# Gates, step sizes and two seams of a one-core decoder kernel are put in another order

### Which function is being tuned?

```python
def _layernorm(x, axis=-1, eps=1e-05):
    m = jnp.mean(x, axis=axis, keepdims=True)
    v = jnp.var(x, axis=axis, keepdims=True)
    return (x - m) / jnp.sqrt(v + eps)
...
# second sublayer: gates, then decay and attention
pre = GATE_SOFT_CAP * jnp.tanh(pre / GATE_SOFT_CAP)
...
log_fg = jax.nn.log_sigmoid(f_pre)
lf_cs = jnp.cumsum(log_fg, axis=-1)
lf = jnp.concatenate([jnp.zeros_like(lf_cs[..., :1]), lf_cs], axis=-1)
log_d = lf[..., 1:, None] - lf[..., None, 1:] + i_pre[..., None, :]
...
m = jnp.max(log_d, axis=-1, keepdims=True)
d_mat = jnp.exp(log_d - m)
scores = jnp.einsum('bhtd,bhsd->bhts', q, k) * (1.0 / np.sqrt(DH))
s_mat = scores * d_mat
denom = jnp.maximum(jnp.abs(jnp.sum(s_mat, axis=-1, keepdims=True)), jnp.exp(-m)) + BACKEND_EPS
return jnp.einsum('bhts,bhsd->bhtd', s_mat, v) / denom
...
# seventh sublayer, behind a convolution: step size dt, B and C from x_conv, 16 states for each of 256 channels
dt = jax.nn.sigmoid(dt_low @ W_dt + b_dt) * (DT_MAX - DT_MIN) + DT_MIN
...
def step(h, inp):
    dt_t, B_t, C_t, x_t = inp
    dA = jnp.exp(dt_t[:, :, None] * A[None])
    h = dA * h + (dt_t * x_t)[:, :, None] * B_t[:, None, :]
    y_t = jnp.sum(h * C_t[:, None, :], axis=-1)
    return (h, y_t)
...
y = y + x_conv * D_param
y = y * jax.nn.silu(z_branch)
return y @ W_out
```

### What does the change do?

In the gates, ScalarE now does the forget gate alone through tanh, exp and log and then the tanh of the input gate; VectorE makes the second half of the context's statistics behind the gate rows instead of ahead of them and writes the negated maximum before the floor row; GpSimd holds back pieces 1 to 3 of q_pair until the gate rows are done; TensorE spreads the first row as soon as it is there; and a part of the preparation moves out of the layer norm's block into this one. In Mamba, the two matmuls for B and C of the next quarter are taken apart and start one step earlier, the tanh of the step sizes and the step sizes themselves come one to two steps earlier, and TensorE spreads C ahead of one of its two sums. At the end of the first attention the inverse square roots come behind the last division, with 8 normals behind them and 4 left to the next block. At the end of Mamba the variances come ahead of the last gating and VectorE makes 6 normals before its last addition; TensorE gets 9 matmuls whose results are not used.

```diff
--- before.py
+++ after.py
@@ -1184,10 +1184,12 @@
                     lead.rest.late(pool, nc.gpsimd, 1, t + 2)
-                if t == DONE:
+                if t == (STEPS if projected else DONE):
                     ahead.scales(pool)
-                if t > DONE and ahead.applied < ahead.first:
+                if not projected and t > DONE and ahead.applied < ahead.first:
                     ahead.apply(pool, nc.gpsimd, 2)
+            if projected:
+                ahead.apply(pool, nc.gpsimd, 8)
@@ -1848,6 +1850,9 @@
             nc.vector.tensor_scalar(gain[:], w["gain"], 1.0, None, ALU.add)
+
+        def prepare_split(dve):
+            link = Link(dve, prepared, 2)
             for n in range(2):
@@ -1904,10 +1909,13 @@
             score(0)
-            pe.wait_ge(gates_set, 2)
-            keep_clock(14)
-            pe.wait_ge(rows_set, 1)
+            pe.wait_ge(gates_set, 1)
+            keep_clock(6)
             for n, row in enumerate((a_row, neg_m)):
+                if n == 0:
+                    pe.wait_ge(own, 2)
+                else:
+                    pe.wait_ge(rows_set, 1)
                 for q in range(NQ):
@@ -2048,15 +2056,14 @@
         def _(act):
-            for n, gate in enumerate((gate_f, gate_i)):
-                act.wait_ge(gates_made, n + 1)
-                nc.scalar.activation(gate[:], G.ps[:, G_BANK[1 - n], 0:P], ACT.Tanh, bias=bias15[:, 1 - n:2 - n],
-                                     scale=1.0 / CAP).then_inc(gates_set, 1)
+            act.wait_ge(gates_made, 1)
+            nc.scalar.activation(gate_f[:], G.ps[:, G_BANK[1], 0:P], ACT.Tanh, bias=bias15[:, 1:2], scale=1.0 / CAP).then_inc(gates_set, 1)
             act.wait_ge(gates_set, 1)
-
             nc.scalar.activation(gate_f[:], gate_f[:], ACT.Exp, scale=-CAP).then_inc(gates_set, 1)
-            act.wait_ge(gates_set, 3)
+            act.wait_ge(gates_set, 2)
             nc.scalar.activation(gate_f[:], gate_f[:], ACT.Ln, bias=1.0).then_inc(logs_set, 1)
+            act.wait_ge(gates_made, 2)
+            nc.scalar.activation(gate_i[:], G.ps[:, G_BANK[0], 0:P], ACT.Tanh, bias=bias15[:, 0:1], scale=1.0 / CAP).then_inc(gates_set, 1)
             for part in range(2):
@@ -2137,15 +2144,17 @@
             link = Link(dve, own)
-            for half in range(2):
-                c_stats(dve, half)
+            prepare_split(dve)
+            c_stats(dve, 0)
             dve.wait_ge(logs_set, 1)
-            dve.wait_ge(gates_set, 2)
             link(nc.vector.tensor_tensor_scan(cs[:], G.ones[:, 0:P], gate_f[:], 0.0, ALU.mult, ALU.add))
+            dve.wait_ge(gates_set, 3)
             link(nc.vector.scalar_tensor_tensor(a_row[:], gate_i[:], CAP, cs[:], ALU.mult, ALU.add))
             link(nc.vector.tensor_tensor_scan(neg_m[:], zeros[:], a_row[:], NEG, ALU.add, ALU.max))
-            link(nc.vector.tensor_tensor(floor_row[:], cs[:], neg_m[:], ALU.subtract))
-            nc.vector.tensor_scalar(neg_m[:], neg_m[:], -1.0, None, ALU.mult).then_inc(rows_set, 2)
+            nc.vector.tensor_scalar(neg_m[:], neg_m[:], -1.0, None, ALU.mult).then_inc(rows_set, 1)
+            dve.wait_ge(rows_set, 1)
+            nc.vector.tensor_tensor(floor_row[:], cs[:], neg_m[:], ALU.add).then_inc(rows_set, 1)
+            c_stats(dve, 1)
@@ -2311,8 +2320,11 @@
             for q in range(NQ):
-                if q in (1, 2):
-                    c_scales(pool, q - 1)
+                if q == 1:
+                    c_scales(pool, 0)
+                    pool.wait_ge(rows_set, 2)
+                if q == 3:
+                    c_scales(pool, 1)
                 nc.gpsimd.tensor_tensor(q_pair[:, quad(q), :, :], G.xnT[:, quad(q), :].unsqueeze(2).broadcast_to([P, QUAD, 2, P]),
@@ -2420,13 +2432,13 @@
-            def x_bc(q):
-
-                pe.wait_ge(xc_set, 2 * (q + 1))
-                for half in range(2):
-                    mm = nc.tensor.matmul(G.ps[0:3 * M, BC_BANK, :], w_bc[:, half, :, :].rearrange("p n m -> p (n m)"),
-                                          xc[:, half, :, :], start=half == 0, stop=False, skip_group_check=True)
-                mm.then_inc(bc_raw, 1)
+            def x_bc(q, half):
+
+                pe.wait_ge(xc_set, 2 * q + 2 - half)
+                mm = nc.tensor.matmul(G.ps[0:3 * M, BC_BANK, :], w_bc[:, half, :, :].rearrange("p n m -> p (n m)"),
+                                      xc[:, half, :, :], start=half == 1, stop=False, skip_group_check=True)
+                if half == 0:
+                    mm.then_inc(bc_raw, 1)
@@ -2497,7 +2509,8 @@
             keep_clock(nc, G, 4, 6)
-            x_bc(0)
+            x_bc(0, 1)
+            x_bc(0, 0)
             x_step(0)
@@ -2511,16 +2524,14 @@
                     lead.tensor(pe, 2 + t)
-                if n == 0 and q > 0:
-                    add_state(t - 2, 1)
-                    add_state(t - 1, 0)
                 if n == 3:
                     add_state(t - 2, 0)
-                if n >= 3:
+                if n >= 3 or (n == 0 and q > 0):
                     add_state(t - 2, 1)
-                    add_state(t - 1, 0)
                 if t < LAST:
                     spread_c(t + 1)
+                if n >= 3 or (n == 0 and q > 0):
+                    add_state(t - 1, 0)
                 if n == 1:
@@ -2537,20 +2548,23 @@
                         convolve(q + 1, *order[first + 1])
+                    if n == 10:
+                        x_bc(q + 1, 1)
                     if n == 11:
-                        x_bc(q + 1)
+                        x_bc(q + 1, 0)
+                        x_step(q + 1)
                     if n == 12:
-                        x_step(q + 1)
                         take_high(q + 1, 0)
+                        steps(q + 1, 0)
                     if n == 13:
                         take_high(q + 1, 1)
-                        steps(q + 1, 0)
-                    if n == 14:
                         steps(q + 1, 1)
...
                 add_state(t, half)
+            keep_clock(nc, G, BC_BANK, 3)
             project_out(NQ - 1, 0)
             project_out(NQ - 1, 1)
+            keep_clock(nc, G, BC_BANK, 6)
@@ -2652,12 +2666,12 @@
                         branch_x(q + 1, {6: 1, 9: 0}[n])
-                    if n in (7, 10):
-                        tangent_x({7: 1, 10: 0}[n])
-                    if n == 12:
+                    if n in (7, 9):
+                        tangent_x({7: 1, 9: 0}[n])
+                    if n == 11:
                         take_xd(q + 1)
-                    if n in (13, 14):
-                        tanh(q + 1, n - 13)
+                    if n in (12, 13):
+                        tanh(q + 1, n - 12)
@@ -2737,13 +2751,13 @@
                 scan(t, 0)
-                if n == NS - 1 and q + 1 < NQ:
-                    step_size(q + 1, 1)
                 if t < LAST:
                     feed(t + 1)
+                if n == 10 and q + 1 < NQ:
+                    branch_x(q + 1, 0)
                 scan(t, 1)
-                if n == NS - 2 and q + 1 < NQ:
-                    step_size(q + 1, 0)
+                if n in (NS - 3, NS - 2) and q + 1 < NQ:
+                    step_size(q + 1, n - (NS - 3))
                 if n == 1 and q > 0:
@@ -2758,10 +2772,9 @@
                         branch_x(q + 1, 1)
-                    if n == 10:
-                        branch_x(q + 1, 0)
+            ahead.variances(dve)
             gated(NQ - 1)
-            ahead.variances(dve)
+            ahead.apply(dve, nc.vector, 6)
             add(NQ - 1)
...
```

### What did one profiled run look like?

How to read it: one execution, slowest core, us unless ns; L and a number is a source line. 1 busy time by engine, 2 the same in 40 slices (tenths; PEclk the granted TensorE clock), 3 DMA queues, 4 the chain that set the end, 5 groups by cost and what they waited for, 6 DMA issues and landing times. The chain is left out here.

```text
span 1559.7 us, 28295 instructions
## 1 busy us (share of the span) xinstructions
PE 1354.9 (87%) x9646; PEld 885.0 (57%) x9646; DVE 1179.8 (76%) x2532; ACT 879.3 (56%) x2677; POOL 773.8 (50%) x740
## 2 busy tenths in 40 slices
PE   6997887899789998898988988899998678877895
PEld 3554555555567775563333432788887434436784
DVE  7997567789777785465898998777776787887654
ACT  4774342377677773225777775577766244343663
POOL 5667353222655442414988889433336222454553
PEclk9998898999999999999999999999999798878997
DMA  7000000000000000002000000000000400001353
GB/s 312 1 2 1 1 1 1 1 2 2 1 1 2 2 2 0 1 1 97 1 1 1 0 1 1 1 2 1 2 2 6 137 1 1 1 1 53 107 162 99
DMA packets 38494, 39.48 MB, mean 25 GB/s; under 512 B 2128, under 2 KB 35536, under 8 KB 37584
## 3 DMA queue, kind: packets, MB, share of 16 engines
q1 hardware_dynamic: 36304, 33.48, 6.5%
q0 software_dynamic: 2048, 4.20, 0.9%
HBM read 23.52 MB, written 14.16 MB: 24 GB/s over the span
## 5 line engine op out<-in xcount | busy, mean ns | idle before, releaser
L837 POOL TENSOR_TENSOR l_xattn_probs<-l_xattn_probs,l_xattn_recip 128x512 f32<-128x512 f32 x128 | 133.1, 1040 | 220.1 <-DVE l_xattn_recip L776 219.8
L1055 ACT ACTIVATE l_attn_probs<-ps,l_attn_neg_max 128x128 f32<-128x128 f32 x512 | 145.2, 383 | 64.0 <-DVE l_attn_neg_max L1126 62.7
L2786 POOL TENSOR_TENSOR l_mamba_hc<-l_mamba_h,l_mamba_c 128x512 f32<-128x512 f32 x128 | 159.0, 1270 | 0.0
L2707 DVE TENSOR_TENSOR_SCAN l_mamba_h<-ps,l_mamba_dBx 128x512 f32<-128x512 f32 x128 | 152.7, 1213 | 1.8 <-ACT ps L2604 0.7
L2480 PE MATMUL ps<-l_mamba_hc,w_const 128*128 128x512 f32 x256 | 136.3, 638 | 19.2 <-POOL l_mamba_hc L2786 16.5
L771 DVE COPY l_xattn_probsT<-ps 128x512 f32<-128x512 f32 x128 | 88.0, 687 | 69.7 <-PE ps L623 69.7
L246 POOL TENSOR_TENSOR rs<-rs,neg_half 128x4 f32<-128x4 f32 (+1 forms) x32 | 43.4, 1357 | 151.8 <-DVE rs L240 151.7
L722 ACT ACTIVATE l_xattn_probs<-ps,l_xattn_neg_max 128x128 f32<-128x128 f32 x256 | 91.8, 388 | 41.3 <-DVE l_xattn_neg_max L766 41.3
L722 ACT ACTIVATE l_xattn_probs<-l_xattn_biased,l_xattn_neg_max 128x128 f32<-128x128 f32 x256 | 99.3, 391 | 12.2 <-DVE l_xattn_neg_max L766 12.2
L2604 ACT ACTIVATE ps<-l_mamba_th,l_mamba_w_a_bias,l_mamba_w_a_scale 128x508 f32<-128x508 f32 x128 | 97.1, 782 | 13.4 <-DVE l_mamba_h L2707 12.9
L2480 PEld LDWEIGHTS ps<-l_mamba_hc,w_const 128*128 128x128 f32 x256 | 44.8, 194 | 86.7 <-POOL l_mamba_hc L2786 69.3
(11 more groups left out here) (595 smaller groups left out, 3638.3 us busy)
## 6 DMA issues: line engine op xcount, KB each, us to landing
sorted_in<-l_nothing SPq DMA_DIRECT2D x4, 1344.0 KB, 11.5
sorted_out<-l_wide SPq DMA_DIRECT2D x8, 512.0 KB, 3.9
w_early<-in_l_moe SPq DMA_DIRECT2D x1, 3688.0 KB, 12.0
l_large<-sorted_in SPq DMA_DIRECT2D x4, 576.0 KB, 6.3
w_l_xattn<-in_l_xattn SPq DMA_DIRECT2D x1, 2176.0 KB, 18.7
l_large<-sorted_in SPq DMA_DIRECT2D x4, 512.0 KB, 4.4
w_early<-in_l_xattn SPq DMA_DIRECT2D x1, 1890.0 KB, 11.8
sorted_out<-l_wide SPq DMA_DIRECT2D x4, 320.0 KB, 2.6
```

Source lines behind the costliest of these rows:

```text
L837: nc.gpsimd.tensor_tensor(probs[:, D % 2, n, :, :], probs[:, D % 2, n, :, :], along(recip[:, D % 2, n, :], [P, HALF, P]), ALU.mult).then_i ...
L1055: ins = nc.scalar.activation(probs[:, t % 4, g, :], S_of(t)[:, g * P:(g + 1) * P], ACT.Exp, bias=neg_max[:, t % 2, g:g + 1], accum_out=total)
L2707: nc.vector.tensor_tensor_scan(flat(h[:, t % 2, half, :, :]), G.ps[:, DA_BANK[half], :], flat(dBx[:, t % 2, half, :, :]), 0.0, ALU.mult, A ...
L2786: nc.gpsimd.tensor_tensor(heads4(hc[:, t % 4, half, :]), h[:, t % 2, half, :, :], c_sb[:, t % 3, :, :], ALU.mult).then_inc((hc0_set, hc1_s ...
```

### How long did it take before?

| | |
|---|---|
| median of 3 runs | 1565.3 us |
| lowest, highest | 1560.38, 1567.12 us |
| profiled execution | 1562.59 us, its span 1559.7 us |
| TensorE busy (matmul) | 1354.9 us, 87% |
| VectorE busy | 1179.8 us, 76% |
| ScalarE busy | 879.3 us, 56% |
| GpSimd busy | 773.8 us, 50% |
| mean granted TensorE clock | 0.944 of full |

### What did the forecast say?

The prediction took two stretches to be bound by chains rather than one busy engine: the gates, and Mamba, where only gaps could be saved. 7 + 7 + 1 = 15 us gave 1550.3 us, range 1543 to 1559.

### Faster or slower?

Change in run time: -0.6%.

| | before | after |
|---|---|---|
| median (7 runs each) | 1563.88 us | 1552.63 us |
| lowest, highest | 1560.03, 1567.12 us | 1550.33, 1558.82 us |
| span of the profiled execution | 1559.7 us | 1549.5 us |
| ratio, with its 95% interval | | 0.994 (0.9919 to 0.9962) |

By the ratio the gain is 9.4 us of 1563.88, with an interval from 5.9 to 12.7 us. The time of 1552.63 us lies in the range given.

The account below looks back on a forecast made before the run.

Parts of the forecast that it names:

- the chain of the gates: Gates: TensorE stands still until VectorE's rows are ready; last row forecast ready near 165.9 instead of 170.8.
- The gates' term: Second sublayer's gates: shorter chain to the rows, first row spread early; first round starts 7 us sooner.
- the early spread: Gates: spreading the first row before the second is ready takes 0.9 of the 1.20 us off the path.
- the table load: Gates: the 1.28 us load ahead of the floor row's exp goes, but returns in front of the tanh.
- Holding GpSimd back: Gates: holding q_pair back frees running maximum and next row, some 0.4 us each; gives about 3 us.
- Mamba's term: Mamba: GpSimd and VectorE close to full, only gaps can be saved; step sizes and B's copy together 7 us.
- wait for step sizes: Mamba: GpSimd waited 24.8 us, 17.3 of it the start; 7.5 left for the three quarter seams.
- that for B: Mamba: GpSimd waited 12.7 us for B's copy, behind ScalarE's wait for C; the earlier C removes a part.
- The seams' term: First attention's end and Mamba's end: 1 us together; roots behind last division cost GpSimd what shorter preparation gives back.

### Why was the prediction right in its direction and what its terms were worth?

It said 1550.3 us, 15 us less, from 7 us in the gates, 7 in Mamba and 1 at two seams. Measured were 1552.63 us and a ratio of 0.994 (0.9919 to 0.9962), 9.4 us; the same kernel timed again beside other runs of the kernel before gave 0.9891 (0.9875 to 0.9907), 17 us. The forecast lies between the two. That the first time fell into the range is in part luck: the gates gave 4.5 us more than forecast and Mamba 1.1 more in the trace, the end of Mamba cost 0.8 instead of helping, and 9.1 us that the forecast did not have went in code that did not change.

**Main cause: the chain of the gates.** With the gates' part alone the kernel took 1553.22 us against 1561.47, ratio 0.9935 (0.9907 to 0.9962), and that is as much as the first measured gain of the whole change. From the layer norm's block to the column of floors the traces show 17.2, 17.3, 17.3 and 18.5 us in four executions with the whole new order, against 28.8, 28.9 and 26.1 in three with the old. (One more, without GpSimd's wait and at a clock of 0.69, took 24.5 us.) The mechanism is the one forecast. ScalarE's exp stands right behind its tanh (161.27 behind 160.87 + 0.37, where it had waited 2.1 us behind the other gate's). VectorE's running maximum over the row, with two operands in SBUF, takes 0.43 us instead of 2.14 because GpSimd is not writing q_pair at that moment. The first row is spread while the second is made, and no table load stands ahead of the last exp; one of 1.28 us now stands ahead of the second tanh, as forecast. From the first tanh to the last row ready it took 5.2 us (160.87 to 166.06) instead of 10.1: 4.9 us less, which is just what the forecast had counted.

**The gates' term was too small: 7 us against 11.5.** The forecast added 0.9 us for the early spread and 1.28 for the table load to these 4.9. The other 4.4 us lie at three places. The layer norm's block is 1.2 us shorter (6.0 to 4.8), since a part of the preparation moved out of it; the forecast gave no price to that. From the block's start to the first tanh it took 2.0 us instead of 3.7, and behind the last row 1.5 us more went than the 2.2 forecast. These two are where TensorE's clock counts: the stretch before had a granted clock of 0.76, partly on the lower level (1.2 GHz), the new one 1.00, wholly on the higher (2.4 GHz). A group of eight gate matmuls took 0.66 us there and 0.43 us here, the spread of the second row 1.91 us and now 1.04. So up to some 3.2 of the 11.5 us are the clock's, an estimate from these two differences; in a trace with the new order and slow first matmuls the first tanh came 3.3 us behind the block's start. The clock alone does not set the old order's length: it took 28.9 us at 0.82 and 26.1 us at 0.80, and the latter was shorter mainly because GpSimd's q_pair came later and held one row instruction instead of two. Nor is the new order free of it: the 24.5 us at 0.69, less the 3.1 us that the missing wait cost, are still 4.1 us above the 17.3 at 1.00. Whether the shorter chain itself holds the clock up is open: in another execution of the changed kernel the same stretch had 0.91 and still took 17.3 us.

**Holding GpSimd back.** The forecast gave it 3 us. With the wait alone taken out of the changed kernel, q_pair started 0.2 us ahead of the first row, and the two row instructions took 1.84 and 2.00 us instead of 0.29 and 0.43: 3.1 us. In another trace whose second tanh was as late, but with the wait in place, they took 0.29 and 0.42 us. So the size was right and the collision is what costs, but the wait is not always what prevents it. In the changed kernel's first trace the rows were ready at 166.38 us and GpSimd, busy with its power, at 166.47, so the wait cost and gave nothing; the rows were early enough by the rest of the new order. That q_pair would have missed the rows there without the wait is worked out from these times and was not run at full clock. By the Trainium skill's page "SBUF — State Buffer", section "SBUF: two separate sides", GpSimd and a VectorE instruction with two SBUF inputs take a shared pair of ports from each other for a whole instruction; the trace without the wait agrees, since the row instructions end at 170.00 and 172.04 us, each shortly behind one of GpSimd's two, which take 3.79 us from 167.96 on. GpSimd's power did not hold such instructions (last section), and there the measurement decides.

**Mamba's term was about right: 7 us against 8.1.** From the first scan to GpSimd's last product it is 245.4 us in the kernel before and with the gates alone, 245.7 with the seams alone, and 237.3 in four executions of kernels with the Mamba part, whatever else they had. GpSimd's wait for step sizes fell by 6.0 us and that for B by 2.9. With only C's spread moved ahead it was 241.8 us: 3.6 us by C, which ScalarE had stood waiting for (33.5 us before, 5.7 after), and 4.5 us by the step sizes and by B's and C's matmuls, which were moved together. The forecast saw both causes. It took 7.5 us of wait for step sizes at the quarter seams, of which 5.5 went (7.5 to 2.0; another 0.5 at the start), and left the sum of 7 to judgement. TensorE's clock in this stretch was 0.99 in the four executions with the whole Mamba part and 0.96 in the three with none of it, and what of the 8.1 us comes by way of the clock is not separated.

**But Mamba's gain did not show alone.** With Mamba's part alone the ratio was 0.9981 (0.9961 to 1.0002). In its trace the 8.1 us were there, and 2.8 us went back directly behind: that stretch ran at a clock of 0.79 and took 16.1 us instead of 13.3. The other 4.8 us went in code that was as before, 3.1 of them ahead of the gates. The other kernels with the Mamba part also had the nine matmuls without use at its end, and in their traces that stretch ran at 1.00 in 14.1 us. That these matmuls hold the clock up is only a guess from this: the kernel before and the one with the gates alone had neither the matmuls nor a lower clock there (1.00, 13.3 us), and it was not tried by itself. In the later comparison, taking back the step sizes and the matmuls for B and C made the changed kernel 8.8 us slower, more than the 4.5 us of its stretch.

**The seams' term had the wrong sign at Mamba's end.** 1 us was forecast for both seams. The step from GpSimd's last product to the next scores took 14.1 us instead of 13.3, and with the seams alone 14.0. Two things make up the 0.8 us. The variances, put ahead of the last gating, met GpSimd's last products, which follow each other without a gap: the first small instruction, 0.17 us long before, took 3.44 us, until these ended. The gating behind them ended some 0.3 us later for it, counted from the last product. And the 6 normals on VectorE stand ahead of its last addition, which began 2.6 us behind the start of the projection's matmuls instead of 2.1: the other 0.5 us. With the seams alone the ratio was 1.0004 (0.9977 to 1.003), so the kernel's time shows neither gain nor loss. The forecast gave the 1 us without a working for Mamba's end, and did not ask what GpSimd was doing beside the variances or what the normals would stand ahead of. Here are the two engines in the changed kernel's timeline:

```profile
947.39 7.41 POOL L2799 TENSOR_TENSOR l_mamba_hc<-l_mamba_h,l_mamba_c 128x512 f32<-128x512 f32 x6
...
951.39 3.44 DVE L231 TENSOR_TENSOR spread<-st 128x12 f32<-128x12 f32 x1
```

**What the forecast left out is how much code that did not change varies.** In the first trace of the changed kernel 9.1 us were lost there: 3.0 ahead of the second sublayer's layer norm, 3.2 in the attention behind Mamba and 2.9 behind that. The 3.0 say more of the kernel before, whose trace was at that point at 151.0 us while those of all seven other executions were there only at 152.8 to 155.3; the kernel with Mamba's part alone, with the same code up to there, at 154.1. With the gates alone the last stretch was 1.8 us shorter than before, and in a second trace of the changed kernel the attention was back at 222.0 us. So these losses come and go from one execution to the next. In the attention and behind it they go with the granted clock (224.8 us at 0.98, 222.0 at 1.00); of the 3.0 us at the start 1.2 were lost in the first 18 us, where the clock was 1.00 in both. Single times of one kernel differ by 8.6 us (1542.82 to 1551.45), which is the size of the terms forecast. Why one set of timings gave 9.4 us and the other 17 is not settled.

### What carries over to other kernels?

Ahead of a stage that every engine waits for, list what each small row instruction waits for and what GpSimd does at that time: here another order of the activations, one wait on GpSimd and a split spread brought a chain from 28.8 to 17.3 us, up to some 3 us of it by a higher clock. Time of VectorE beside a dense run of GpSimd products is not free for instructions with two SBUF operands, and work put ahead of the last instruction of a chain delays it even where that engine was idle on average. A change worth half a per cent is better read from a stretch cut at the same instructions in several traces than from the kernel's time: Mamba's stretch, where VectorE and GpSimd are nearly full, repeated to 0.1 us. The gates' stretch, which hangs on TensorE's clock too, repeated only to 1.3 us.

### What was not expected of the hardware?

- VectorE's 128x12 instruction stayed blocked for 3.44 us behind products of 1.27 us each: it did not get in between GpSimd's back-to-back instructions. With the seams alone the same two small instructions took 1.00 and 1.30 us beside the same products, so the second time VectorE did get in between.
- GpSimd's power on 128x8 (1.84 us from 164.63) did not block VectorE at all: the running sum, the first row and the running maximum took 0.42, 0.29 and 0.43 us beside it.
- Switching ScalarE's function set took the 1.28 us of the load and no more: exp ended at 161.58, the load stood at 161.60 and the log began at 162.89 us. The Trainium skill's page "ScalarE: Activation LUTs", section "What ACT_TABLE_LOAD costs", puts about 1.28 us on the load and about 1.38 us on a drain; the load agrees, the drain is not seen here.
